# A graph and Mamba kernel: residual rows kept in DRAM, and adj*x of the last layer spread over other steps

## The edit

The 2 MB of residual rows are stored to DRAM at the start of the fourth layer and loaded again, a chunk at a time, ahead of each output. Their SBUF place becomes the buffers of chunk 0, and chunk k then takes region k, so that adj*x of a chunk may end half a chunk later. The 96 matmuls of adj*x are cut into other parts: 8, 16 and 16 in steps 13, 14 and 15 of the chunk three ahead, and 14 each in steps 4, 6, 7 and 11 of the chunk two ahead. Before the first step fewer of them run between the steps of chunk 0's preparation.

```diff
+        x_dram = nc.dram_tensor("x_rows", [P, N], F32).ap()
...
-            w_pairs = z2_pairs + [region(1)[2:4], region(1)[6:8]]
+            first = [xs2[:, i * CH:(i + 1) * CH] for i in range(8)]
+            w_pairs = z2_pairs + [first[2:4], first[6:8]]
+            residual = first[4:6]
...
             def own(k):
-                v = region(k + 1 if k + 1 < NC else 2)
+                v = region(k) if k else first
...
                 elif step in ("z0", "z1"):
...
-                    if i == 0 and k + 1 < NC:
-                        act.wait_ge(m["ax_ps"], k + 2)
-                    if i == 0 and k + 1 == NC:
-                        act.wait_ge(m["o_ps"], 2)
+                    if i == 0 and k == 0:
+                        act.wait_ge(m["x_out"], 16)
...
             def dve_out(dve, seq, c):
                 dve.wait_ge(m["o_ps"], c + 1)
+                dve.wait_ge(m["x_back"], 16 * (c + 1))
...
-                nc.vector.tensor_tensor(osb, PB[:, :], xs2[:, c * CH:(c + 1) * CH], ALU.add).then_inc(m["o_read"], 1)
+                nc.vector.tensor_tensor(osb, PB[:, :], residual[c % 2], ALU.add).then_inc(m["o_read"], 1)
...
                     sp.dma_start(cw_all, conv_w.partition_broadcast(P)).then_inc(m["cw_in"], 16)
+                    sp.dma_start(x_dram, xs2).then_inc(m["x_out"], 16)
...
+                    def x_load(c):
+                        if c == 0:
+                            sp.wait_ge(m["x_out"], 16)
+                            sp.wait_ge(m["yz_rdy"], NH)
+                        if c >= 2:
+                            sp.wait_ge(m["o_read"], c - 1)
+                        sp.dma_start(residual[c % 2], x_dram[:, c * CH:(c + 1) * CH]).then_inc(m["x_back"], 16)
...
+                        if n == 4 and c:
+                            x_load(c - 1)
+                        if t == TN - 1:
+                            x_load(c)
...
-                    pe_ax(pe, 1, 0, 24)
+                    pe_ax(pe, 1, 0, 12)
                     pe_prep(pe, 0, "h")
-                    pe_ax(pe, 1, 24, 72)
+                    pe_ax(pe, 1, 12, 54)
                     pe_prep(pe, 0, "hT")
-                    pe_ax(pe, 1, 72, 96)
+                    pe_ax(pe, 1, 54, 66)
                     pe.wait_ge(m["wk_rdy"], K)
                     for i, step in enumerate(("z0", "z1", "x0", "x1", "dbc", "dt0", "dt1")):
                         pe_prep(pe, 0, step)
-                        pe_ax(pe, 2, 12 * i, 12 * (i + 1))
-                    pe_ax(pe, 2, 84, 96)
+                        if i < 3:
+                            pe_ax(pe, 1, 66 + 10 * i, 76 + 10 * i)
+                        else:
+                            pe_ax(pe, 2, 10 * (i - 3), 10 * (i - 2))
...
-                        if n >= AX_FROM and c + 3 < NC:
-                            pe_ax(pe, c + 3, AX_N * (n - AX_FROM), AX_N * (n - AX_FROM + 1))
-                        if n == 0 and 1 <= c < NC - 2:
-                            pe_ax(pe, c + 2, AX_N * (S - AX_FROM), 3 * T)
+                        for step, ahead, lo, hi in AX_PARTS:
+                            if n == step and c + ahead < NC:
+                                pe_ax(pe, c + ahead, lo, hi)
...
+                    for step in ("z0", "z1", "x0"):
+                        act_prep(act, 0, step)
                     act_prep(act, 1, "ax")
-                    for step in ("z0", "z1", "x0", "silu", "stage", "dt0", "dt1", "exp", "p", "ln"):
+                    for step in ("silu", "stage", "dt0", "dt1", "exp", "p", "ln"):
                         act_prep(act, 0, step)
-                    act_prep(act, 2, "ax")
...
-                        if n == 1 and 1 <= c < NC - 2:
+                        if n == 12 and c < NC - 2:
                             act_prep(act, c + 2, "ax")
...
-        AX_FROM, AX_N = 9, 12
+        AX_PARTS = [(13, 3, 0, 8), (14, 3, 8, 24), (15, 3, 24, 40), (4, 2, 40, 54), (6, 2, 54, 68), (7, 2, 68, 82), (11, 2, 82, 96)]
```

More of the change, by code:

```diff
@@ L1175, in build @@
                  "prod_v prod_p summed yz_rdy o_ps o_read ovar orstd o_rdy o_out osb_free A_rdy "
-                 "cw_in wk_rdy stage_rdy bc_out sp_p sp_a zs_rdy hpow opow lnc_rdy").split()
+                 "x_out x_back cw_in wk_rdy stage_rdy bc_out sp_p sp_a zs_rdy hpow opow lnc_rdy").split()
         m = {n: sem("m_" + n) for n in names}
```

## The computation

```python
x = _layernorm(x + L0(x, adj)); x = _layernorm(x + L1(x, adj)); x = _layernorm(x + L2(x, adj))
# fourth layer; x is (4096, 128)
h = relu(adj @ x @ gcn_w + gcn_b)
h = (h - mean(h)) * rsqrt(var(h) + 1e-5) * ln_g + ln_b
xz = h @ w_in                       # (4096, 512)
xc, z = xz[:, :256], xz[:, 256:]
u = silu(causal_conv4(xc) + conv_b)
dbc = u @ w_xp                      # 8 + 16 + 16 columns
dt = softplus(dbc[:, :8] @ w_dt + b_dt)
B, C = dbc[:, 8:24], dbc[:, 24:]
# scan over the 4096 rows, 256 channels x 16 states:
hst = exp(dt * A) * hst + dt * B * u;   y = sum_n(hst * C) + u * D_skip
out = _layernorm(x + (y * silu(z)) @ w_out)
```

## Where the time went without the edit

| what | value |
|---|---|
| median of three runs | 1189.75 us (1189.4 to 1192.93) |
| profiled execution, its own time | 1191.09 us |
| its span | 1189.0 us |
| TensorE (PE) busy in the span | 1023.1 us (86%) |
| VectorE (DVE) | 821.6 us (69%) |
| ScalarE (ACT) | 590.2 us (50%) |
| GpSimd (POOL) | 554.0 us (47%) |
| HBM read, written | 137.57 MB, 2.62 MB |

### Its profile

The page is one execution under the profiler, slowest core; times in us unless marked ns, Lnnn a source line. Parts: engine busy times, 40 slices in busy tenths (PEclk is TensorE's granted clock), DMA queues, the critical chain, the costliest instruction groups (busy, mean ns, idle before and its releaser), DMA issues.

```text
span 1189.0 us, 14505 instructions
## 1 busy us (share of the span) xinstructions
PE 1023.1 (86%) x4822; PEld 516.1 (43%) x4822; DVE 821.6 (69%) x1389; ACT 590.2 (50%) x1204; POOL 554.0 (47%) x550
## 2 busy tenths in 40 slices
PE   4776789999983999999996899999999999788573
PEld 3454455554442555554442343444444343333131
DVE  5779889980346644443107688888988888898984
ACT  3567878860223111111136647666675766667541
POOL 0000000000120000000007889989898998999993
PEclk9685789999996999999997999999999999888888
DMA  8758888940000000000012333334333343344441
GB/s 279 233 195 285 285 290 303 316 169 1 1 1 10 1 1 1 1 1 1 18 47 80 126 109 138 126 120 142 115 130 130 124 142 118 126 133 142 138 138 37
DMA packets 64383, 141.18 MB, mean 119 GB/s; under 512 B 8744, under 2 KB 13616, under 8 KB 64304
## 3 DMA queue, kind: packets, MB, share of 16 engines
q1 hardware_dynamic: 64304, 140.22, 35.3%
HBM read 137.57 MB, written 2.62 MB: 118 GB/s over the span
## 4 chain that ended last, share of the span: by engine, by line
PE 24%; POOL 15%; issue 9%; DVE 2%; ACT 1%; POOLq 0%; ACTq 0%; DVEq 0%
PE bank L1601 9%; PE bank L697 9%; POOL z L1755 6%; POOL z L1763 3%; POOL big L1755 3%; PE bank L1571 2%; POOL big L1763 1%; PE bank L1586 1%; POOL big L1739 1%; PE bank L1577 1%; PE bank L1612 1%; DVE bank L1802 1%; POOL mst L1729 1%; PE bank L1551 1%; PE bank L1548 1%
## 5 line engine op out<-in xcount | busy, mean ns | idle before, releaser
L1755 POOL TENSOR_TENSOR z<-big 128x512 f32<-128x512 f32 x184 | 228.8, 1272 | 11.1 <-PE bank L1601 10.6
L1601 PE MATMUL bank<-z,ident 128*128 128x512 f32 x368 | 188.4, 645 | 37.0 <-DVE z L1809 30.8
L729 PE MATMUL bank<-z,big 128*128 128x388 bf16 x1024 | 171.1, 329 | 18.2 <-DVE z L798 18.2
L1713 ACT ACTIVATE bank<-big,alog 128x512 f32<-128x512 f32 x256 | 166.4, 685 | 40.1 <-DVE big L1791 24.1
L697 PE MATMUL bank<-big,z 128*128 128x512 fp8e4 x768 | 173.6, 379 | 1.0 <-PEq L705 1.0
L437 PE MATMUL bank<-big,z 128*128 128x512 fp8e4 x672 | 161.9, 387 | 0.2 <-DVE big L625 0.2
L514 ACT ACTIVATE z<-z 128x1024 f32<-128x1024 uint32 x128 | 134.7, 1054 | 40.1 <-DVE q_mem L554 39.8
L1802 DVE TENSOR_TENSOR_SCAN bank<-bank,state,z 128x512 f32<-128x512 f32 x94 | 116.7, 1282 | 40.9 <-POOL z L1755 17.5
L729 PEld LDWEIGHTS bank<-z,big 128*128 128x128 fp8e4 x1024 | 99.7, 97 | 89.4 <-DVE z L798 18.4
L625 DVE CAST big<-bank 128x1024 fp8e4<-128x1024 bf16 x96 | 117.1, 1221 | 26.0 <-PE bank L461 24.8
L1601 PEld LDWEIGHTS bank<-z,ident 128*128 128x128 f32 x368 | 72.7, 205 | 132.2 <-issue 59.0
(11 more groups left out here) (205 smaller groups left out, 1265.7 us busy)
## 6 DMA issues: line engine op xcount, KB each, us to landing
z<-in_adj_dram SPq DMA_DIRECT2D x128, 512.0 KB, 4.8
big<-bc_rows SPq DMA_DIRECT2D x256, 256.0 KB, 3.4
out_dram<-q_mem SPq DMA_DIRECT2D x8, 256.0 KB, 2.5
z<-in_L_gnn_conv_w_dram SPq DMA_DIRECT2D x1, 512.0 KB, 3.6
bc_rows<-big SPq DMA_DIRECT2D x8, 64.0 KB, 3.0
win<-in_L_gnn_w_in_dram SPq DMA_DIRECT2D x1, 256.0 KB, 2.7
wout<-in_L_gnn_w_out_dram SPq DMA_DIRECT2D x1, 128.0 KB
big<-in_L_gnn_W_dram SPq DMA_DIRECT2D x1, 64.0 KB, 1.8
```

Of the source, the lines that this page charges most:

```text
L729: last = nc.tensor.matmul(bank[r % 8][:, 0:ZW], at8[:, r, jb, :], z2[:, jb, 0:ZW], start=(jb == 0), stop=(jb == T - 1))
L1601: nc.tensor.matmul(Y[h][:, :], ident[:, :], w_pairs[pair(t)][h], start=first_of_chunk(t), stop=last_of_chunk(t)).then_inc(m["summed"], 1)
L1713: nc.scalar.activation(decay(t, h)[:, :], own(c)["dt"][h], ACT.Exp, scale=Aneg[:, h, n:n + 1])\
L1755: nc.gpsimd.tensor_tensor(w_pairs[pair(t)][h], own(c)["dtu"][h], bs[t % BUFS], ALU.mult)\
```

## Timing with the edit

Run time went up by 1.8%.

The changed kernel takes 1213.82 us (median of four, 1208.08 to 1215.17) against 1190.18 us for the kernel before, measured beside it: a ratio of 1.0176, 95% interval 1.0143 to 1.0209. The profiled execution took 1213.31 us, its span 1211.3 us.

| stretch | before | after | difference |
|---|---|---|---|
| to the begin of the fourth layer | 565.4 | 563.6 | -1.9 |
| from there to GpSimd's first product (dt*u of chunk 0) | 62.33 | 53.26 | -9.07 |
| from there to dt*u of chunk 7 | 477.96 | 509.03 | +31.07 |
| the last chunk and the end | 83.26 | 85.42 | +2.16 |

The account below looks back on a forecast made before the run. It took TensorE (65.9 us busy per chunk) and GpSimd (floor 64.3) as nearly full, late sums holding GpSimd's buffers. 1189.75 - 9 (four chunks) - 9 (start) - 1 (chunk 0) + 0.5 = 1171 us, range 1163 to 1183.

Parts of the forecast that it names:

- The start: Chunk 0's preparation through TensorE: fewer adj*x matmuls ahead of h, after h and hT, and in six later gaps; 9 us gained.
- The residual in DRAM: New transfers should hide: storing 2 MB takes at most 20 us from about 566, z0's result comes near 586.
- four chunks of 68.5 us to become 66.2: Four equal loop chunks: spreading adj*x into TensorE's idle steps brings each to about 66.2 us, 9 us gained together.
- The chunk without adj*x: Loop stretch that had no adj*x: gets 56 matmuls, 12 us onto 51.47, still beneath GpSimd; 0.5 us more.
- Chunk 0: First chunk of the loop: keeps 96 matmuls in its 75.00 us, four buffer pairs; 1 us gained.
- The way to the slower side: Parts in steps 4 to 7 delay GpSimd's sums every chunk and the store holds z0 back: about 1195 us, chance 0.04.

## Review

### Why the prediction was wrong

**Main cause.** More than half of adj*x, 56 of the 96 matmuls, was moved to steps 4, 6, 7 and 11, ahead of results of TensorE for which ScalarE waits, and ScalarE makes the decays of the scan in the same order of work. TensorE came later to dbc, dt0 and dt1, and to the end of the adj*x that ScalarE now copied in step 12; the decays and softplus behind these waits came late, and GpSimd, the fullest engine, waited in the end: 9.3 us a chunk in place of 3.6, with 64.6 us of work as before. A chunk went from 68.5 to 74.3 us. With the old places of adj*x and the old step of its copy put back, the rest of the change kept, the kernel took 1183.20 us against 1191.78 for the kernel before, and 68.51 us a chunk.

**The two parts of it.** With the changed kernel's copy alone moved on to step 13, a chunk took 71.7 us and the kernel 1202.14: 2.6 of the 5.8 us are the copy's. With only the new places on the kernel before, whose copy stands in step 1, it took 71.7 us as well, and the kernel 1200.61: 3.2 us are the places'. How the 3.2 us divide between ScalarE's waits and TensorE's late sums was not settled. In both kernels GpSimd's own waits stood about 1 us each above those of before for ScalarE's copy of the scan's state, for the sums and for the output's statistics. Taking dbc, dt0 and dt1 forward by one or two steps, with the copy in step 13, gave 69.9 us a chunk.

**The start: right.** Forecast were 9 us, from fewer matmuls ahead of h, hT and z0 and in the gaps behind; the stretch from the layer's begin to the first product went from 62.33 to 53.26 us, 9.07 us less.

**The residual in DRAM: right for the transfers.** The store was bounded at 20 us and landed in 9.1; no output waited visibly for its load. The last chunk and the end took 2.2 us more, for which the forecast had no term: TensorE's last 8 matmuls of sums took 5.67 us in place of 3.70, at a lower granted clock (0.65 in that stretch in place of 1.00). Whether that hangs on the residual is open.

**The step that failed: four chunks of 68.5 us to become 66.2.** From x0 of a chunk to x0 of the next the four took 74.3, 75.5, 74.3 and 74.3 us, 24 us more in place of 9 less. The forecast took TensorE, 65.9 us busy of 68.5, for the limit, said that its bunched adj*x made the sums late for GpSimd, and took its idle time in steps 2 to 8 for room. But GpSimd had waited for no sum at all in such a chunk (only in chunk 0, 10.6 us before and after): its single wait was 3.6 us for ScalarE's copy of the scan's state. The idle time of TensorE was the distance that let dbc, dt0 and dt1 be on time: ScalarE waited 0.6 us for dbc before and 8.1 us after. The list of GpSimd's waits in one chunk, read before, would have shown that there were no late sums to cure. What late adj*x did cost went through ScalarE: its copy of a finished adj*x in step 1 waited 5.26 us, and the state's copy behind it ran at 852.90, some 2 us after the first half of the scan (an estimate from the scan's 2.45 us from 849.43 on). So up to about 2 us a chunk may have been there to win, by another way than the forecast's; no run tests that by itself.

The Trainium skill says in "Perfetto Trace Analysis", in the note at its head, that matmul busy time is a bad measure of how near a kernel is to its limit, because matmuls are pipelined. Busy time misled here too: TensorE was busy 65.96 us in a chunk of 68.53, and GpSimd waited for none of its sums.

The Trainium skill says in "Perfetto Trace Analysis", section "Sequencer Loop", that an engine's instruction, once pushed into its queue, waits for its semaphores. The trace agrees for ScalarE, and shows that what stood behind waited too: the decay behind the copy of dbc ran only when the 8.09 us of waiting were over.

**The chunk without adj*x: 0.5 us more forecast, 9.0 measured.** It was to take 56 matmuls beneath GpSimd's 64.3 us, "12 us onto 51.47". From x0 to x0 it went from 65.4 to 74.3 us with TensorE only 62.8 us busy: what counted was not whether the matmuls fit but which waits they stood ahead of. Chunk 0 was forecast to gain 1 us and, from x0 to x0, gained 0.3 (74.85 to 74.55).

**The way to the slower side was half seen.** The forecast's worst case put the parts in steps 4 to 7 ahead of the sums for GpSimd, with 1195 us and a chance of 0.04. Three of the four parts were the right ones. But the wait for sums is 1.1 of GpSimd's 9.3 us; the rest came through ScalarE and VectorE, and the copy in step 12, behind the part of step 11, was not looked at.

### What to carry to other kernels

Idle time on an engine that feeds others is not room to be filled: ask which engine waits next for what stands behind it in its order, and what stands behind that wait in the other engine's order. Before moving work to relieve a bound, list what the fullest engine waits for in one period, and follow each of these waits back through the engines between: an engine that ends none of them is not what the period hangs on, however busy it is. A copy or any step that waits for another engine goes behind the work that the period needs, not ahead of it: here that one place was worth 13.9 us of the loop.

### What was not expected of the hardware

The store of 2,048 KB landed in 9.1 us, where stores of 256 KB take 2.5 to 2.6 us each: 3.6 times as long for eight times the bytes, so that multiplying the small store's time gave more than twice the real one. The two differ in layout as well: the kernel writes the small one in rows of 512 bytes and the large one in 16 KB per partition, and no run separates the two.
